# Graph layer with layer norm: resident pairs of x exchanged in each visit instead of once per pass

**Trace summary.** The page is one execution under the profiler, slowest core; times in us unless marked ns, Lnnn a source line. Parts: engine busy times, 40 slices in busy tenths (PEclk is TensorE's granted clock), DMA queues, the critical chain, the costliest instruction groups (busy, mean ns, idle before and its releaser), DMA issues. The chain is left out here.

```text
span 913.6 us, 14373 instructions
## 1 busy us (share of the span) xinstructions
PE 896.6 (98%) x4000; PEld 738.4 (81%) x4000; DVE 757.8 (83%) x1133; ACT 651.4 (71%) x884; POOL 210.3 (23%) x295
## 2 busy tenths in 40 slices
PE   8999999999999999999999999999999999999995
PEld 6778888888888888887888888888888888888884
DVE  5777787888979797897776798898898988989886
ACT  5786666666666666677787786777867767778674
POOL 5222212131222222121122113122121131211302
PEclk9999999999999999999999999999999999999998
DMA  9998969799897979799996998989989999899861
GB/s 139 173 124 125 106 95 106 86 121 91 115 105 100 105 100 105 103 144 122 178 151 75 125 152 92 139 118 122 149 105 133 133 107 148 111 128 149 93 178 53
DMA packets 96669, 109.70 MB, mean 120 GB/s; under 512 B 6720, under 2 KB 92480, under 8 KB 95488
## 3 DMA queue, kind: packets, MB, share of 16 engines
q0 software_dynamic: 73440, 80.50, 85.7%
q1 hardware_dynamic: 23200, 28.84, 10.2%
HBM read 293.86 MB, written 16.78 MB: 340 GB/s over the span
## 5 line engine op out<-in xcount | busy, mean ns | idle before, releaser
L455 PE MATMUL acc<-s_ring,t_parts 128*128 128x512 f32 x3136 | 736.2, 394 | 0.2 <-ACT s_ring L541 0.2
L455 PEld LDWEIGHTS acc<-s_ring,t_parts 128*128 128x128 f32 x3136 | 587.9, 188 | 124.5 <-DVE s_ring L768 0.8
L768 DVE TENSOR_TENSOR s_ring<-edges 128x1536 fp32r<-128x1536 uint8 x224 | 393.3, 1756 | 102.9 <-PE acc L455 89.8
L549 ACT ACTIVATE s_ring<-edges 128x1024 fp32r<-128x1024 uint8 x224 | 237.2, 1059 | 160.7 <-PE acc L455 90.9
L255 POOL DMA_DIRECT2D edges<-adj x255 | 183.6, 729 | 601.1 <-DVE deg_bytes L777 361.6
L541 ACT ACTIVATE s_ring<-edges 128x1024 fp32r<-128x1024 uint8 x256 | 267.9, 1047 | 7.4 <-PE acc L455 2.5
L777 DVE TENSOR_TENSOR deg_bytes<-deg_bytes,edges 128x512 uint16 (+1 forms) x256 | 107.5, 420 | 2.6
L417 PE MATMUL acc<-s_ring,t_parts 128*128 128x512 f32 x384 | 99.9, 392 | 4.4 <-ACT s_ring L541 2.9
L417 PEld LDWEIGHTS acc<-s_ring,t_parts 128*128 128x128 f32 x384 | 71.4, 188 | 22.1 <-ACT s_ring L541 4.0
L762 DVE TENSOR_TENSOR edges<-edges 128x1024 uint16<-128x1024 uint16 x128 | 87.7, 685 | 0.9 <-issue 0.8
L590 ACT ACTIVATE x_raw<-rows,neg_mean 128x256 f32<-128x256 f32 x56 | 28.6, 510 | 52.9 <-DVE neg_mean L865 52.9
(11 more groups left out here) (82 smaller groups left out, 335.5 us busy)
## 6 DMA issues: line engine op xcount, KB each, us to landing
edges<-adj POOLq DMA_DIRECT2D x255, 256.0 KB, 10.6
c_first<-c_sb SPq DMA_DIRECT2D x8, 1024.0 KB, 3.9
x_raw<-x SPq DMA_DIRECT2D x56, 128.0 KB, 7.0
c_sb<-c_first POOLq DMA_DIRECT2D x14, 512.0 KB, 7.0
out<-rows SPq DMA_DIRECT2D x56, 128.0 KB, 5.9
x_raw<-x SPq DMA_DIRECT2D x8, 512.0 KB, 10.3
x_raw<-x POOLq DMA_DIRECT2D x4, 512.0 KB, 15.5
c_sb<-x POOLq DMA_DIRECT2D x4, 512.0 KB, 13.4
```

The source lines that it names most:

```text
L455: done = nc.tensor.matmul(acc[b][:, :], t_parts[:, t, part * PRODUCTS + f, :], s_ring[:, ring, s, :], start=(t == 0 and part == 0), stop=( ...
L549: nc.scalar.activation(s_ring[:, ring, S1:A22 + 1, :], edges[:, slot, 2:5:2, :], ACT.Copy).then_inc(converted, 1)
L768: nc.vector.tensor_tensor(s_ring[:, ring, S3:S4 + 1, :], edges[:, slot, 1:4, :], edges[:, slot, 0:3, :], ALU.subtract).then_inc(subtracted, 1)
```

**Starting point.**

| what | value |
|---|---|
| time, median of 3 | 915.75 us (915.13 to 915.83) |
| the profiled execution: its own time, and its span | 915.32 us, 913.6 us |
| TensorE matmuls (PE) busy | 896.6 us, 98% |
| VectorE (DVE) busy | 757.8 us, 83% |
| ScalarE (ACT) busy | 651.4 us, 71% |
| 16 DMA engines, share of the span: the queue with the `adj` loads, the queue with the others | 85.7%, 10.2% |
| bytes landed by DMA | 109.70 MB |
| a load of edges (256 KB as bytes), median from issue to landing | 10.6 us |
| VectorE, one group of two pairs: L723, L726, L728, L743, L751, each | 0.69, 0.43, 0.42, 0.95, 1.22 us |
| granted TensorE clock, mean | 0.996 |

**Computes.**

```python
a   = adj.astype(float32)                 # adj: 8192 x 8192, 0 or 1, int32
deg = a.sum(axis=0)
agg = einsum('ji,jd->id', a, x) / deg[:, None]      # x: 8192 x 256
h   = relu(einsum('id,kd->ik', agg, U))             # U: 256 x 256
out = layernorm(x + h, axis=-1)                     # eps 1e-5
```

**Change tried.** Visit v, of 16, now takes pairs (2v + t) mod 32 for step t, where v mod 8 is the chunk: a visit leaves its first two resident pairs behind and takes two new ones, which are loaded, summed and split while the visit before it runs, into the places of two pairs that it has used. The visits v and v + 8 of a chunk together take all 32 pairs. Only the first visit is plain. The new pairs are loaded by SyncE, in the second pass behind the last store of a chunk. The B12 blocks of the first visit no longer have a buffer of their own, and `sums` no longer shares `rows`. In the first visit the splits of B for steps t+1, t+2 are made in odd steps t, and the sums are split in the even steps behind. The loops of SyncE over chunks and of TensorE over visits are unrolled.

```diff
-    GROUPS = [(0, 1), (1, 1)] + [(p, 2) for p in range(2, PAIRS, 2)]
+    def pair_of(v, t):
+        return (2 * v + t) % PAIRS
+    def place_of(v, t):
+        return (2 * v + t) % STEPS
+    GROUPS = [(0, 1), (1, 1)] + [(p, 2) for p in range(2, STEPS + 2, 2)]
+    SUMLESS, SPLIT_APART = 2, len(GROUPS) - 1
...
-        sums = rows[:, :, :].rearrange("p k d -> p (k d)").rearrange("p (s b d) -> p s b d", b=4, d=P)
+        sums = sbuf("sums", [P, 2, 4, P], fp32)
+        x_later = x_raw[:, 2:4]
-        b12 = sbuf("b12", [P, B12_OWN, 2, P], fp32r)
...
+        def later_group(v, c):
+            slots = slice(2 * c, 2 * c + 2) if isinstance(c, int) else bass.ds(2 * c, 2)
+            return Group(slots, x_later, sums[:, 0:2], (pairs_reloaded, v * 16),
+                         v + (FIRST_SPLITS - 1), v + (FIRST_FORMED - 1), products(v, 1, PRODUCTS))
...
# SyncE
+            for v in range(1, FIRST + 2):
+                load_pairs(v)
+                if v == 1:
+                    sp.dma_start(u_sb[:, :, :], u_t_halves).then_inc(u_loaded, 16)
+                if v <= FIRST:
+                    spill(v - 1)
+                if v == 1:
+                    wait_formed(FIRST_FORMED, FIRST_SPLITS)
+                    for k in range(OUTS):
+                        load_x_res(tile_of(k), k)
+            for c in range(LAST):
                 for m in range(TILES):
...
+                if c < LAST - 2:
+                    load_pairs(c + FIRST + 2)
# TensorE
-            plain_visit(0, before=False)
-            visit(1, 1, after_plain=True)
-            with pe.Fori(2, CHUNKS) as c:
-                visit(c, 1)
-            plain_visit(FIRST)
...
+            plain_visit()
+            for v in range(1, VISITS - 1):
+                if v == FIRST + 1:
+                    pe.wait_ge(u_loaded, 16)
+                    pe.wait_ge(consts_ready, 2)
+                visit(v)
# ScalarE, first visit
+                    convert_plain(0, t, t >= RING)
+                    if t % 2 == 0 and t > 2:
+                        split_sums(first_group(group_of(t - 2)))
+                    convert_other(0, t, t >= RING)
+                    if t < STEPS - 1 and (t % 2 == 1 or t == 0):
+                        split_b12(group_of(t + 1))
+                        split_blocks(first_group(group_of(t + 1)))
# ScalarE, other visits
+                    if after_plain:
+                        if t == 2:
+                            split_blocks(first_group(group_of(STEPS)))
+                        if t == 4:
+                            split_sums(first_group(group_of(STEPS)))
+                    if group is not None:
+                        if t == 7:
+                            split_blocks(group)
+                        if t == 9:
+                            split_sums(group)
# VectorE, first visit
+                    if t < STEPS - 1 and (t % 2 == 1 or t == 0):
+                        split_b12(group_of(t + 1))
+                        split_blocks(first_group(group_of(t + 1)), after_b12=True)
                     if t % 2 == 0:
+                        if t > 2:
+                            split_sums(first_group(group_of(t - 2)))
+                        if t:
+                            sum_blocks(first_group(group_of(t)))
+                        add_edges(0, t, t == 0)
+                    count_edges(0, 0, t, t > 0, plain=True)
# VectorE, other visits
+                    if after_plain:
+                        if t == 3:
+                            sum_blocks(first_group(group_of(STEPS)))
+                        if t == 4:
+                            split_blocks(first_group(group_of(STEPS)))
+                        if t == 5:
+                            split_sums(first_group(group_of(STEPS)))
+                    if group is not None:
                         if t == 6:
+                            sum_blocks(group)
                         if t == 9:
+                            split_blocks(group)
                         if t == 11:
+                            split_sums(group)
```

More of the change, by code:

```diff
@@ L2 @@
 from concourse import mybir
+from collections import namedtuple
 from contextlib import ExitStack
@@ L80, in build_graph_norm @@
     LAST_DONE = {P1: 3, P2: 4, P6: 6, P5: 8, P3: 10, P7: 12, P4: 14}
-    B12_OWN, B12_RING = 4, 6
-    GROUPS = [(0, 1), (1, 1)] + [(p, 2) for p in range(2, PAIRS, 2)]
[L86 to L90, removed]
+    B12_PLACES, B12_RING = 12, 6
+    def pair_of(v, t):
[4 more added lines that the diff above has]
+    SUMLESS, SPLIT_APART = 2, len(GROUPS) - 1
+    FIRST_SPLITS = SPLITS * SPLIT_APART + 1
+    FIRST_FORMED = len(GROUPS) - SUMLESS
+    Group = namedtuple("Group", "slots raw sums loaded splits formed freed")
     def group_of(pair):
@@ L127, in build_graph_norm, with raw_of, raw_tiles @@
         rows = sbuf("rows", [P, OUTS, D], fp32)
-        sums = rows[:, :, :].rearrange("p k d -> p (k d)").rearrange("p (s b d) -> p s b d", b=4, d=P)
-        def sums_of(g):
-            return sums[:, slots_of(g, 2)]
+        sums = sbuf("sums", [P, 2, 4, P], fp32)
         x_raw = sbuf("x_raw", [P, RAWS, 4, P], fp32)
[L138 to L145, removed]
+        def raw_of(first, count):
+            place = first % FIRST_RAWS
+            return (x_raw if place < RAWS else c_raw)[:, place % RAWS:place % RAWS + count]
+        def raw_tiles(raw):
+            return raw.rearrange("p s b d -> p (s b d)").rearrange("p (t d) -> p t d", d=D)
+        x_later = x_raw[:, 2:4]
         x_tiled = x_raw[:, :, :, :].rearrange("p k b d -> p (k b d)").rearrange("p (t d) -> p t d", d=D)
@@ L154, in x_last @@
             return x_last_first[:, m] if m < TILES // 2 else x_last_second[:, m - TILES // 2]
-        b12 = sbuf("b12", [P, B12_OWN, 2, P], fp32r)
         def b12_places(first, count):
-            if first < B12_OWN:
-                return b12[:, first:first + count]
-            ring, k = (first - B12_OWN) // B12_RING, (first - B12_OWN) % B12_RING
+            ring, k = divmod((first + B12_PLACES - 4) % B12_PLACES, B12_RING)
             return s_ring[:, ring, S3:S4 + 1, :].rearrange("p b c -> p (b c)").rearrange(
@@ L189, in build_graph_norm @@
         u_loaded = sem("u_loaded")
-        pairs_loaded = [sem(f"pairs_loaded{k}") for k in range(len(PASS_GROUPS[0]))]
-        pairs_reloaded = [sem(f"pairs_reloaded{k}") for k in range(len(PASS_GROUPS[1]))]
+        pairs_loaded = [sem(f"pairs_loaded{k}") for k in range(len(GROUPS))]
+        pairs_reloaded = sem("pairs_reloaded")
         b_high = sem("b_high")
@@ L261, in load_first_pairs @@
                 if pair >= FIRST_RAWS:
[L262 to L265, removed]
+                    earlier = first_group(group_of(pair + count - 1 - FIRST_RAWS))
+                    pool.wait_ge(t_summed, 3 * earlier.formed + 3)
+                    pool.wait_ge(b_ready, earlier.splits + SPLITS)
+                group = first_group(g)
+                pool.dma_start(raw_tiles(group.raw), columns(pair, count)).then_inc(group.loaded[0], 16)
             def merge(c, half, count):
@@ L300, in _ @@
                     load_first_pairs(group_of(t))
-                load_edges(0, t, t, t >= SLOTS)
-            with pool.Fori(1, CHUNKS) as c:
+                load_edges(0, t)
+                if t == STEPS - 2:
+                    load_first_pairs(group_of(STEPS))
+            for v in range(1, VISITS):
                 for t in range(STEPS):
[L304 to L314, removed]
+                    load_edges(v, t)
+                    if v > FIRST and t == SLOTS - 1:
+                        pool.wait_ge(spilled, 16 * CHUNKS)
+                        merge(v - FIRST - 1, C11, 5)
+                    if v > FIRST and t == SLOTS:
+                        merge(v - FIRST - 1, C21, COMBINES)
             load_last()
@@ L320, in _, with wait_formed, load_pairs @@
         def _(sp):
-            def load_pairs(g):
-                sp.dma_start(raw_tiles(g), columns_of(g)).then_inc(loads_of(g)[0], 16)
+            def wait_formed(formed, splits):
+                sp.wait_ge(t_summed, 3 * formed)
+                sp.wait_ge(b_ready, splits)
+            def load_pairs(v):
+                if v == 1:
+                    wait_formed(FIRST_FORMED - 1, FIRST_SPLITS - 1)
+                else:
+                    wait_formed(FIRST_FORMED + v - 1, FIRST_SPLITS + v - 1)
+                sp.dma_start(raw_tiles(x_later), columns(pair_of(v, STEPS), 2)).then_inc(pairs_reloaded, 16)
             def spill(c):
@@ L336, in store @@
                 sp.dma_start(out_tiles[tile], rows[:, k]).then_inc(stored[k], 16)
[L339 to L357, removed]
-                for m in range(TILES):
[L359 to L366, removed]
+            first = first_group(0)
+            sp.dma_start(raw_tiles(first.raw), columns(0, 1)).then_inc(first.loaded[0], 16)
+            for v in range(1, FIRST + 2):
[4 more added lines that the diff above has]
+                    spill(v - 1)
```

(164 more changed lines are left out.)

132 lines of the change are left out of this document (28 added, 104 removed).

**Forecast.** The prediction took TensorE to bound the kernel and summed 915.75 - 8.8 (second plain visit) - 2.5 (first visit's waits) + 1.0 (exchange) = 905.4 us, with a range of 901.5 to 910.5.

**Outcome.** The edit saved 1.1% of the run time.

The kernel after takes 905.18 us (904.32 to 905.46), the kernel before 915.65 us beside it: a ratio of 0.9885, with a 95% interval of 0.9868 to 0.9902. It is faster by 1.15%. The prediction was 905.4 us.

What follows compares the result with a forecast made beforehand.

Steps and rivals of the forecast that it cites:

- TensorE bounds the kernel, and a visit without waits costs what its matmuls cost: Whole kernel: TensorE busy 896.6 of 913.6 us; a visit in seven products runs without a gap, 0.228 us per matmul.
- The plain visit costs its 32 extra matmuls and a wait for copies: Second plain visit: 59.85 us for 256 matmuls, with a 1.53 us wait for ScalarE's copies; replacing it gives back 8.8 us.
- The prediction's product of matmuls and pace: Visit replacing the second plain one: 224 matmuls times 0.228 us is 51.0 us.
- The first visit gives 2.5 us from two waits behind splits of sums: First visit: TensorE's waits of 1.50 and 1.47 us for ScalarE's conversions shrink by about 2.5 us as splits come later.
- The exchange costs TensorE 1 us in the visit after the plain one and nothing elsewhere: Visit after the plain one: two exchanges, 7.4 us of VectorE, charged 1 us; in other visits TensorE should not notice.
- the inference from the average: Second-pass visits: VectorE idles 6.1 us, the exchange adds 3.7 us, 2.4 us remain, so TensorE should not notice.
- The added x loads cost nothing: x loads: 14 more pairs, 3.7 MB, cost nothing; edge loads land in 10.6 us, issued some six 3.2 us steps ahead.
- The strongest way to the other side: Steps 6 to 11, six second-pass visits: subtractions 3 us late would cost TensorE 18 us, kernel about 922 us.

Runs made afterwards that it cites:

- the two other kernels with the new order: The kernel after without the exchange's sums and splits, 902.51 us, and the kernel after without the later visits' x loads, 904.93 us.

**Why the prediction was right, and two of its terms were not.**

The change made the kernel faster from 915.65 to 905.18 us, and 905.4 us had been predicted. The main cause is that the second plain visit is gone. It had lasted 59.85 us, and the visit in seven products that stands in its place takes 50.77 us: 9.1 us of the 11.1 us by which the profiled span shrank.

- **TensorE bounds the kernel, and a visit without waits costs what its matmuls cost: right.** TensorE is busy for 889.8 of 902.5 us after, and the new visit 8 takes 50.77 us for 224 matmuls, 227 ns each; the prediction had 51.0 us and a gain of 8.8 us. The prediction's 0.228 us per matmul is not what the row it was taken from gives, 112 matmuls in 25.79 us or 0.230 us, since that row holds the tail of the last matmul; 0.227 us was measured. The Trainium skill, "TensorE: Matmul & The Clock Gate", section "Back-to-back issue gap", puts the gap of isolated matmuls of N columns at N/2.4 + 2.5 ns, 216 ns for 512 columns, and the sustained spacing of a stream of weight loads and matmuls at about 131 ns for 512 columns. This visit is such a stream, and its trace has 227 ns: it does not agree with the 131 ns, and lies 5% above the 216 ns. The measurement decides.
- **The plain visit costs its 32 extra matmuls and a wait for copies: right for the kernel before.** At 0.227 us each its 256 matmuls are 58.0 us of the 59.85 us. The 1.8 us left are the wait for ScalarE's copies, 1.53 us of TensorE and 1.96 us of its weight loads, and no other wait of TensorE stands in that visit. But the matmuls were not all that held it. With one product of eight left out of it, in the kernel before, it fell only by 5.1 us of the 7.3 us that those matmuls are worth, to 54.77 us. Of the 4.0 us by which it then exceeded an ordinary visit the wait for the copies is one part; the others are new waits for conversions that ScalarE ran late, once after it had waited 2.28 us for a load of x that the same visit needed. A kernel that had merely reached 14 matmuls a step in that visit would have taken 910.96 us. The prediction's product of matmuls and pace gave the right number because the exchange in every visit also loads and splits a visit ahead, so that the new visit is an ordinary one.
- **The first visit gives 2.5 us from two waits behind splits of sums: the step that failed is which waits go.** It gave 4.3 us, and 0.3 us more before its first matmul. Of the two waits of TensorE that the prediction counted, the one of 1.47 us went. The other, of 1.50 us at step 1, mostly stayed (1.15 us): the split of sums ahead of it is gone, but ScalarE now waits there for a load of edges, 1.64 us. What the prediction left out went too: the wait of 0.72 us between them, and five later waits of the weight loads, 0.33 us each, for a conversion that ran behind a split of sums. That adds up to 0.35 + 1.47 + 0.72 + 1.65 = 4.2 us. With the old order put back into the kernel after, the first visit took 63.98 us again instead of 59.65 (63.97 before), and the kernel 909.22 us; so the order is the cause of the 4.3 us. In the two other kernels with the new order the first visit took 59.44 and 59.93 us.
- **The exchange costs TensorE 1 us in the visit after the plain one and nothing elsewhere: the 1 us was right, the nothing was wrong.** Visit 1 lost 0.9 us. But visit 2 lost 0.4 us, visits 3 to 7 0.1 us each, and visits 9 to 15 with the end 0.6 us in sum, 2.6 us in all. With the exchange's sums and splits left out the kernel took 902.51 us and visits 2 to 7 were back at 50.8 us. The failed step is the inference from the average. VectorE was to have 2.4 us of idle time left in a visit of the second pass, and had 2.7 us; but this says nothing of the steps at a visit's start, where it combines the sums of the visit before. For visit 4 it began that work after 0.53 us of idle time instead of 0.40, then went without a named idle time to the subtraction of step 4, and the weight loads waited 0.28 us for that subtraction instead of 0.16. A delay of 0.13 us there already reached TensorE.
- **The added x loads cost nothing: right.** With the later ones left out and all the splitting kept the kernel took 904.93 us, against 905.18.
- **The strongest way to the other side, subtractions 3 us late in each of six second-pass visits, did not come:** at the worst such a visit, 58.43 us before, took 58.72 us. Its price was also added up wrong: 905.4 + 18 is 923.4 us, not about 922.

That the sum came out within 0.3 us is luck: the first visit gave 2.1 us more than predicted, with its start, the exchange took 1.6 us more, and these two misses nearly cancelled. Term by term the profiled span gives 9.1 + 4.6 - 2.6 = 11.1 us; the medians differ by 10.5 us.

What stays open is why VectorE begins the combining 0.13 us later in visit 4 (visits 3 to 7 have nearly the same wait in step 4, 0.26 to 0.29 us), and what makes visit 8 different. That visit has the same work but does not run in VectorE's and ScalarE's loops, has 0.26 us of idle time at that place and loses nothing (50.77 us). No run tests it.

**What to carry to other kernels.**

Where resident data has to be replaced, replace a little in every stage, one stage ahead. Every stage can then use the cheap form of the work, and the load's latency is off the path. Price this by the stage that it removes against an ordinary stage, not by the instruction count alone. The work that it spreads lands on a helper engine with idle time; look for that idle time in the steps where the engine has the least lead, not in the mean of the stage. In a start-up stage, let the converting engine convert what the bound engine needs next before it splits what is needed later. Here five waits of 0.33 us added up to as much as a single long one, and they showed in the waits of the weight loads, not in those of the matmuls.

**What the runs showed of the hardware.**

Waits of the weight loads of only 0.26 to 0.48 us lengthened the matmul stream though TensorE counted as busy throughout: in visits 1 to 7 after, PE was busy for 357.57 of 357.65 us, and still 1.97 us were lost against before, with the same number of matmuls. TensorE's loss is better read from the length of a stage with a known number of matmuls than from its idle time.

The DMA share stood at 0.93 to 1.11 in the stretches of both kernels. In visits 1 to 7 it was still no bound: with the later x loads left out, 108 instead of 118 GB/s and a share of 0.97 instead of 1.00, that stretch kept its 357.65 us.
